# Other double steps for turns and routing, the last two sequences summed on chip, and an earlier bias for the last tiles

**Trace summary.** One profiled execution on the slowest core, in us unless ns is written; L12 is line 12 of the kernel. 1 busy time (PEld: TensorE's weight loads), 2 busy tenths in 40 slices (PEclk: granted clock), 3 DMA queues, 4 the chain that ended last, 5 costly groups with the idle time before them and its releaser, 6 DMA issues.

```text
span 1142.2 us, 29597 instructions
## 1 busy us (share of the span) xinstructions
PE 1084.7 (95%) x9116; PEld 943.5 (83%) x9116; DVE 775.0 (68%) x3498; ACT 866.3 (76%) x3118; POOL 590.2 (52%) x560
## 2 busy tenths in 40 slices
PE   6889979998999999999999999999999999999994
PEld 4778868877888888888888888888888888888883
DVE  5765666578677676776776776766767767767762
ACT  2676756677778878878888788788788887887883
POOL 2312217875546776667675555554554455554522
PEclk9999989999999999999999999999999999999997
DMA  9575313311112222222222222422212222222213
GB/s 242 176 224 158 107 47 99 107 25 28 26 22 38 39 39 36 35 27 41 36 37 39 43 29 43 110 40 39 41 24 36 39 41 36 41 29 32 38 18 92
DMA packets 91630, 68.53 MB, mean 60 GB/s; under 512 B 17811, under 2 KB 85037, under 8 KB 91350
## 3 DMA queue, kind: packets, MB, share of 16 engines
q0 software_dynamic: 37936, 23.24, 16.4%
q1 hardware_dynamic: 45222, 39.21, 11.4%
q10 hardware_dynamic: 8320, 4.19, 1.4%
HBM read 39.97 MB, written 34.88 MB: 66 GB/s over the span
## 4 chain that ended last, share of the span: by engine, by line
PE 78%; DVE 7%; ACT 7%; issue 3%; DMA 3%; SPq 1%; DVEq 0%; POOL 0%; ACTq 0%; POOLq 0%
PE p_o L922 13%; PE p_acc L936 8%; PE p_sa L867 7%; PE p_h L758 6%; ACT probs L664 5%; PE p_v L758 4%; PE p_v L760 4%; PE p_v L759 4%; PE p_h L760 4%; PE p_h L759 4%; PE p_sk L872 4%; PE p_qk L993 3%; PE p_sb L867 2%; PE p_qk L758 2%; PE p_qk L759 2%
## 5 line engine op out<-in xcount | busy, mean ns | idle before, releaser
L664 ACT ACTIVATE probs<-masked_s,neg_max 128x256 f32<-128x256 f32 (+1 forms) x1024 | 450.9, 447 | 4.7 <-DVE neg_max L1228 4.5
L566 POOL DMA_INDIRECT sum_dram<-yu,slots x144 | 230.1, 1598 | 243.6 <-DMA sum_dram<-yu,slots 115.4
L1257 DVE TENSOR_TENSOR hgl<-p_h,h 128x256 f32<-128x256 f32 x208 | 88.1, 424 | 203.6 <-ACT h L684 200.9
L553 POOL DMA_INDIRECT xu<-xn_dram,slots x144 | 146.7, 1018 | 114.9 <-PE p_o L978 73.8
L684 ACT ACTIVATE h<-p_h 128x256 f32<-128x256 f32 x208 | 77.9, 375 | 165.3 <-PE p_h L760 165.3
L664 ACT ACTIVATION_READ_ACCUMULATOR probs<-masked_s,neg_max 128x1 f32 x1024 | 197.7, 193 | 0.0
L922 PE MATMUL p_o<-probs,vs 128*64 128x256 f32 (+1 forms) x2048 | 194.7, 332 | 2.6 <-ACT aT L696 1.8
L922 PEld LDWEIGHTS p_o<-probs,vs 128*64 128x64 f32 x2048 | 127.2, 136 | 56.2 <-issue 3.4
L872 PE MATMUL p_sk<-qk 64*128 64x128 f32 x1024 | 168.5, 285 | 0.0
L542 POOL DMA_INDIRECT slots_dram<-pairs,slot_row x128 | 126.7, 989 | 60.6 <-issue 37.2
L872 PEld LDWEIGHTS p_sk<-qk 64*128 64x128 f32 x1024 | 142.4, 187 | 5.0
(11 more groups left out here) (195 smaller groups left out, 2703.4 us busy)
## 6 DMA issues: line engine op xcount, KB each, us to landing
xnT_dram<-xnT SPq DMA_DIRECT2D x32, 256.0 KB, 2.6
xT<-xnT_dram SPq DMA_DIRECT2D x30, 256.0 KB
xg<-in_L_attn_source SPq DMA_DIRECT2D x16, 256.0 KB, 3.2
xs<-in_L_attn_source ACTq DMA_DIRECT2D x8, 512.0 KB, 6.2
xn_dram<-xg SPq DMA_DIRECT2D x16, 256.0 KB, 3.5
sum_dram<-yout POOLq DMA_DIRECT2D x31, 128.0 KB
xu<-xn_dram,slots POOLq DMA_INDIRECT x144
sum_dram<-yu,slots POOLq DMA_INDIRECT x144
```

Source lines behind the costliest of these rows:

```text
L553: pool.indirect_dma_start(out=xu[:, u.r % 2, i, :], out_offset=None, in_=xn_dram[:, :], in_offset=bass.IndirectOffsetOnAxis(ap=slots[:, t, ...
L566: pool.indirect_dma_start(out=sum_dram[:, :], out_offset=bass.IndirectOffsetOnAxis(ap=slots[:, 2 * u.r + i, 0:1].bitcast(U32), axis=0), in ...
L664: ins = act.activation(probs[:, k % 2, x, hh, cols], masked_s[:, x, hh, cols], ACT.Exp, bias=neg_max[:, x, hh, kt:kt + 1], scale=-1.0, acc ...
```

**Starting point.**

| what | before |
| --- | --- |
| median of 3 runs | 1144.99 us (1143.06 to 1145.67) |
| the profiled execution: its own time | 1144.17 us |
| the profiled execution: its span | 1142.2 us |
| TensorE busy | 1084.7 us (95%) |
| VectorE busy | 775.0 us (68%) |
| ScalarE busy | 866.3 us (76%) |
| GpSimd busy | 590.2 us (52%) |

**Task.**

```python
x = L0_attn_source
xn = _layernorm(x, axis=-1)
x = x + _L0_attn_ref(xn, ...) + _L0_ffn_ref(xn, ...)

# attention
q = jnp.einsum('bld,hdk->bhlk', source, Wq) + bq[None, :, None, :]     # k, v alike
scores = jnp.einsum('bhqd,bhkd->bhqk', q, k) / math.sqrt(dk)
attn = jax.nn.softmax(scores + mask, axis=2)                           # axis 2: over the queries
out = jnp.einsum('bhqk,bhkd->bhqd', attn, v)
return heads @ Wc + bc

# experts
logits = xt @ gate_w.T
scores = jax.nn.softmax(logits.astype(jnp.float32), axis=-1)
idx = jax.lax.top_k(scores + gate_b, TOP_K)[1]
weights = jnp.take_along_axis(scores, idx, axis=-1)
cw = jnp.sum(jax.nn.one_hot(idx, E) * weights[..., None], axis=1)
y = jnp.einsum('etf,edf->etd', swiglu(h1 * h3), w2) + b2[:, None, :]
routed = jnp.einsum('te,etd->td', cw, y)
shared = sh @ sw2.T + sb2
return (routed + shared).reshape(inp_shape)
```

**Patch.** The double steps of the turns and of the second half's routing are others. GpSimd adds the routed tiles of the last three double steps that carry such tiles one double step earlier, and VectorE gives them their bias at the head of a double step in place of its later part; in double step 124 the sequence is added ahead of the tiles. Sequence 30 is no longer added in memory: like the last one, it is summed on chip from rows of `sum_dram`, and stored. VectorE's subtraction for a turned group (`split_xnT`) stands behind the second mask part, in place of behind the first.

```diff
--- before.py
+++ after.py
@@ -46,23 +46,28 @@
 
 def seq_added_at(k, end):
 
-    if k == DS * (end - 1) + 2:
-        return end - 2
     return k // DS - 2 if k % DS == 0 and 0 <= k // DS - 2 < end - 2 else None
+
+
+def duo_added_at(k, end):
+
+    u = Duo(k - 3 if k >= DS * (END_R - 1) + 4 else k - 4, end)
+    return u if u.routed else None
 
 
 def order_of_adds(end):
 
     of_tile, of_seq, n = {}, {}, 0
     for k in range(DS * end + 3):
-        if Duo(k - 4, end).routed:
-            for i in range(2):
-                of_tile[Duo(k - 4, end).r, i] = n
-                n += 1
         b = seq_added_at(k, end)
         if b is not None:
             of_seq[b] = n
             n += 1
+        u = duo_added_at(k, end)
+        if u is not None:
+            for i in range(2):
+                of_tile[u.r, i] = n
+                n += 1
     return of_tile, of_seq, n
 
 
@@ -167,7 +172,7 @@
         slots = sb("slots", [P, HALVES * RT, 2], I32)
 
         xT = [sb(f"xT{par}", [P, 2, L], F32R) for par in range(2)]
-        last_sum = sb("last_sum", [P, KT, P])
+        last_sum = sb("last_sum", [P, 2, KT, P])
         yout = [sb(f"yout{par}", [P, KT, P]) for par in range(2)]
 
         qk = sb("qk", [P, 2, 2, L])
@@ -288,12 +293,13 @@
         out_stored = sem("out_stored")
         last_in = sem("last_in")
         last_based = sem("last_based")
-
-        group_turns = (0, 1, 2, 3, 5, 6, 7, 9, 10, 11, 14, 15, 17, 18, 19)
-        w13_turns = (4, 8, 12, 16, 20, 22, 23, 24)
-        w2_turns = (26, 27)
-        max_at, softmax_at, first_at, second_at = (9, 21), (10, 22), (11, 23), (12, 24)
-        count_at, place_at, place_first_at, place_second_at = (13, 25), (13, 25), (14, 26), (15, 27)
+        last_but_one = sem("last_but_one")
+
+        group_turns = (0, 1, 2, 4, 5, 6, 8, 9, 10, 14, 16, 17, 18, 20, 21)
+        w13_turns = (3, 6, 7, 15, 19, 22, 23, 27)
+        w2_turns = (11, 24)
+        max_at, softmax_at, first_at, second_at = (9, 22), (10, 23), (11, 24), (12, 25)
+        count_at, place_at, place_first_at, place_second_at = (13, 26), (13, 26), (14, 27), (15, 28)
 
         def at(table, k, first=0):
             return table.index(k) + first if k in table else None
@@ -474,11 +480,13 @@
             for k in range(LAST):
                 dstep(k)
             sp.wait_ge(added, 16 * adds)
-            sp.dma_start(last_sum[:, :, :], sum_dram[END_R * L:TOKENS].rearrange("(t p) d -> p t d", p=P)).then_inc(last_in, 16)
-            copy_out(TOKENS // HALVES, END_R * L)
-            sp.wait_ge(y_ready, B)
-            sp.dma_start(out_rows[END_R * L:TOKENS].rearrange("(t p) d -> p t d", p=P), yout[(B - 1) % 2][:, :, :]).then_inc(out_stored, 16)
-            sp.wait_ge(out_stored, 48)
+            sp.dma_start(last_sum[:, :, :, :].rearrange("p s t d -> p (s t) d"),
+                         sum_dram[(B - 2) * L:TOKENS].rearrange("(n p) d -> p n d", p=P)).then_inc(last_in, 16)
+            copy_out(TOKENS // HALVES, (B - 2) * L)
+            for b, done in ((B - 2, last_but_one), (B - 1, y_ready)):
+                sp.wait_ge(done, B if b == B - 1 else 1)
+                sp.dma_start(out_rows[b * L:(b + 1) * L].rearrange("(t p) d -> p t d", p=P), yout[b % 2][:, :, :]).then_inc(out_stored, 16)
+            sp.wait_ge(out_stored, 64)
 
 
         @block.gpsimd
@@ -579,15 +587,17 @@
                 e = at(w13_turns, k + 1)
                 if e:
                     fix_w13(e)
+                if seq_added_at(k, B) is not None and k >= DS * END_R:
+                    add_seq(seq_added_at(k, B))
                 for i in range(2):
                     if duo(k + 2).routed:
                         gather(duo(k + 2), i)
                     if i == 1:
                         scatter_slots(1, k, 0, min(1, scatters_at(1, k)))
-                    if duo(k - 4).routed:
-                        add_tile(duo(k - 4), i)
+                    if duo_added_at(k, B):
+                        add_tile(duo_added_at(k, B), i)
                 scatter_slots(1, k, 1, scatters_at(1, k))
-                if seq_added_at(k, B) is not None:
+                if seq_added_at(k, B) is not None and k < DS * END_R:
                     add_seq(seq_added_at(k, B))
                 scatter_slots(0, k, 0, scatters_at(0, k))
 
@@ -1294,22 +1304,26 @@
                 base = out_bias[:, 2, :].unsqueeze(1).to_broadcast([P, KT, P])
                 if b == B - 1:
                     dve.wait_ge(last_based, 1)
-                    base = last_sum[:, :, :]
+                    base = last_sum[:, 1]
                 dve.tensor_tensor(yout[b % 2][:, :, :], p_acc[:, 0:L].rearrange("p (t d) -> p t d", t=KT), base, ALU.add).then_inc(y_ready, 1)
 
-            def base_of_last():
+            def sum_last():
                 dve.wait_ge(last_in, 16)
-                dve.tensor_tensor(last_sum[:, :, :], last_sum[:, :, :], out_bias[:, 2, :].unsqueeze(1).to_broadcast([P, KT, P]),
+                dve.wait_ge(y_ready, B - 1)
+                dve.tensor_tensor(yout[B % 2][:, :, :], yout[B % 2][:, :, :], last_sum[:, 0], ALU.add).then_inc(last_but_one, 1)
+                dve.tensor_tensor(last_sum[:, 1], last_sum[:, 1], out_bias[:, 2, :].unsqueeze(1).to_broadcast([P, KT, P]),
                                   ALU.add).then_inc(last_based, 1)
 
             def dstep(k):
                 u = duo(k)
+                if duo(k - 3).routed and k >= DS * END_R:
+                    add_bias(duo(k - 3))
                 mask_and_max(k, 0)
-                if group_at(k - 1) is not None:
-                    split_xnT(group_at(k - 1))
                 if u.there:
                     unit_product(u, 0)
                 mask_and_max(k, 1)
+                if group_at(k - 1) is not None:
+                    split_xnT(group_at(k - 1))
                 mask_and_max(k, 2)
                 mask_and_max(k, 3)
                 if u.there:
@@ -1345,7 +1359,7 @@
                         place_tiles(h)
                     if k == place_second_at[h]:
                         place_choice(h, 1)
-                if duo(k - 3).routed:
+                if duo(k - 3).routed and k < DS * END_R:
                     add_bias(duo(k - 3))
                 invert_denom(k)
                 scale_values(k)
@@ -1362,7 +1376,7 @@
                     if k == place_second_at[h]:
                         number_tiles(h)
                 if k == LAST + 1:
-                    base_of_last()
+                    sum_last()
                 if k > DS and k % DS == 1:
                     finish(k // DS - 1)
                 if u.there:
```

**Estimate beforehand.** TensorE was taken to bound nearly the whole run (1084.7 of 1142.2 us busy), except the tail and early part. 1144.99 - 8 (tail) - 7 (early part) = 1130 us, with 1124 to 1137 us holding it 8 times in 10.

**Outcome.** New time over old: 0.9861, so faster.

| what | before | after |
| --- | --- | --- |
| median (lowest to highest) | 1145.33 us (1143.06 to 1146.31), 4 runs | 1129.08 us (1127.78 to 1130.21), 4 runs |
| ratio | | 0.9861 (0.9841 to 0.988) |
| the profiled execution: its own time | 1144.17 us | 1128.38 us |
| the profiled execution: its span | 1142.2 us | 1126.5 us |
| TensorE busy | 1084.7 us | 1085.9 us (96%) |

The kernel is 16 us faster. No engine does less work; what went is idle time of TensorE.

What follows compares the result with a forecast made beforehand.

Steps and rivals of the forecast that it cites:

- The two terms: Tail, about -8 us; early part, where turns and routing stall TensorE, -7 us.
- The adds start some 8 us earlier and are one shorter: Tail: sequence 30's add (4.4 us with gap) leaves the chain, which starts some 8 us earlier; adds end near 1120 us.
- The last sum 6.4 us earlier, less 1 us for the bias in front of the masks: Tail: last sum starts about 6.4 us earlier; against it, bias ahead of masks in three double steps, perhaps 1 us.
- The last store, 5.9 us beside the copy, 3 us alone: Kernel's end: the big copy runs ahead of the last store, which falls from 5.9 us to an estimated 3 us.
- Of the early waits, 10.5 us together, 7 us count: Early part: count's 5.7 us wait for logits and five expert inputs' 4.8 us go; 7 of 10.5 us counted.
- The discount of 3.5 us: Early part: VectorE's own work of those double steps remains and becomes the bound, so only 7 of 10.5 us counted.
- The strongest way to the other side: New turns and later second-half routing stall TensorE by 15 to 20 us, giving about 1148 us; chance of slower 0.03.

**Why the prediction was right, point by point.**

The main cause of the measured 16 us is idle time of TensorE taken away in two places. Double steps 12 and 13 together give 8.5 us (25.84 to 17.36 us). In double step 13 the count of the first half no longer waits for logits of a late group, which gives 4.6 us, 1.2 us of it by TensorE's clock (granted 0.75 before, 1.00 after); double step 12 gives 3.9 us, as its expert input no longer waits 2.1 us for a group's subtraction and the group's and the expert's turns left it. In the tail, from double step 124 on, the chain of adds no longer ends behind TensorE and the last store no longer runs beside the big copy to the output, which gives 9.4 us (47.56 to 38.16 us); with only the tail changed it was 9.4 us too. Double steps 14 to 29 take 2.8 us back, and the long middle gives 0.7 us.

**1130 us forecast, 1129.08 us measured: right**, and in direction, range and both places too. The two terms, 8 us for the tail and 7 us for the early part, measured 9.4 and 5.7 us (double steps 1 to 29), or 6.3 us with the 0.7 us of the long middle. The sum is closer than its terms: one was too small and the other too large.

**The adds start some 8 us earlier and are one shorter, so that TensorE's end becomes the bound: right, the head start mis-sized.** Counted from the start of double step 124, the first tile's add is issued 5.0 us earlier, not 8: its bias, at 1092.29 us, stands 0.34 us behind VectorE's last work of the double step before. That was enough. With the bias late again the tail grew by 4.7 us, and with sequence 30 added in memory again by 4.3 us; in both the adds ended later, and the copy, which starts behind them, ran beside the last store again.

**The last sum 6.4 us earlier, less 1 us for the bias in front of the masks: right.** Double step 124 takes 9.31 us in place of 8.24, and falls back to 8.24 with the bias late. The next two take 6.85 and 6.88 us against 6.85 and 6.77: only the first one pays, not all three. Within the tail the last sum begins 40.8 - 35.5 = 5.3 us earlier.

**The last store, 5.9 us beside the copy, 3 us alone: too little.** The 3 us was an estimate with no row behind it; issued when the copy had landed, the store took 1.8 us. From the start of the last sum to the end of the span it was 6.8 us and is 2.7, a gain of 4.1 where 2.9 was counted. With sequence 30 back in memory the last sum began only 0.5 us later, but the end came 4.3 us later, so most of what that add costs comes by way of the store, which then lands 0.7 us behind the copy.

The Trainium skill, "DMA: Bandwidth & Descriptors", in its anatomy of one transfer, says that the fixed cost of a transfer is mostly the time until its write is confirmed, not its setup. For the adds the trace agrees in so far as their time hardly goes with their size: before, a tile of 128x128 took 3.18 to 3.66 us to land in the chain of waits and a sequence of twice the size 3.67 us. That it is the confirmation that takes this time, no run here shows.

**Of the early waits, 10.5 us together, 7 us count: near in size, but not by the working given.** The discount of 3.5 us had no row behind it; double steps 1 to 29 got 5.7 us shorter. The waits that it named did go. The five double steps with the 4.8 us of expert inputs that waited for a group's subtraction (4, 8, 12, 16 and 20) take 46.7 us together in place of 54.4, as the groups' own work left them too, and the one with the count 9.2 us in place of 13.8. But the others of double steps 1 to 29 got 6.6 us longer, as the turns went there and new waits came up. Double steps 1 to 11 show it: two of the waits, 0.7 us each, were in 4 and 8, which got 1.2 us shorter each, and the whole stretch took 92.87 us against 92.88, as TensorE now waits longer in the transposes and gates of the groups. So the reason given, that VectorE's work remains and becomes the bound, holds, but the work also moved, and the clock was left out of the sum (1.2 us in double step 13).

Moving one group's turn so that its logits came late again made double steps 12 and 13 10.05 us longer and the kernel 1137.05 us in place of 1127.07, with the expert turn still away from double step 12. Of this, 4.65 us lie in double step 13 with the count, and 5.4 us in double step 12, where an expert input waited 2.5 us for the subtraction again. In that kernel the matmuls behind the count's wait start 0.21 us apart, those at full clock 0.12 us.

The Trainium skill, "TensorE: Matmul & The Clock Gate", part 1, says that the array's default is half its clock, and activity releases it. The trace agrees: in the 2.35 us behind the 5.65 us wait the granted clock was 0.50, that is 1.2 GHz, and with the wait gone that of the double step is 1.00, that is 2.4 GHz.

**What the prediction didn't price: the subtraction one mask part later.** VectorE masks the scores of a double step in four parts, and the change puts its subtraction for a turned group behind the second part in place of the first. The sum left this out. It costs 2.3 us in double steps 14 to 29: put back, that stretch took 136.80 us in place of 139.13 and the kernel 1127.07 us. With the subtraction late, TensorE's gate waits 1.75 us for it in place of 1.07 in double step 15, and the matmuls behind that wait run at the lower clock (10.49 us against 8.82 for the double step).

**The strongest way to the other side, new stalls from the new turns that outweigh both gains: there, but small.** Double step 6 takes 9.04 us against 11.10, double step 5 10.42 against 7.28; this evens out before double step 12. The second half's routing, one double step later, makes double step 29 longer: 11.89 against 8.03 us. Some 1.5 us of that is the clock, which fell in this execution and not in every one: two others with the same routing took 10.35 us there. But putting the routing back one double step brought the wait into 28 and another into 24, and double steps 14 to 29 took 140.29 us. So that stall goes with VectorE's placement; what it collides with was not resolved.

**What to carry to other kernels.**

When a chain of dependent transfers ends a kernel, look at what is issued behind its end as well: a big copy that starts when the chain ends holds the last small store up, and getting the chain over early gave 4.1 us there beside 5.3 us for the chain itself. A wait of the matmul engine isn't worth its length: with a wait of 5.65 us gone, its double step got 4.6 us shorter, 3.4 us of it idle time, since shorter waits came up in its place, and 1.2 us by the clock of the matmuls behind it. A sum of waits from the profile isn't a sum of gains either: two double steps that lost a wait of 0.7 us each got 1.2 us shorter each, and their neighbours gave all of it back. Only a cut of the span at fixed points of the program shows what is left, and it should be fine enough to keep two waits apart: double steps 12 and 13 taken as one would credit a single wait with 8.5 us.

**What the runs showed of the hardware.**

Whether TensorE's clock falls behind a short wait isn't told by the wait's length here. In double step 15, behind a wait of 1.07 us, the granted clock was 0.84 in the kernel before and 1.00 in the one with the early subtraction and the new tables (9.36 against 7.75 us busy for 71 matmuls). In double step 29, behind a wait of 2.07 us, it was 0.86 in the kernel after, and behind one of 2.05 us it was 1.00 with the bias late (11.89 against 10.35 us). What decides it no run shows. With the new tables, double step 15 took 10.5 to 11.1 us in the four profiled executions with the later subtraction, and 8.8 us in the two with the earlier one. A store of 128 KB took 1.8 us when the copy had landed and 4.4 to 5.9 us when issued beside a copy of 1792 or 1920 KB, and landed 0.4 to 1.1 us behind the copy. The lead-in, with the first loads and the preparation of the weights, is nearly the same program in all kernels and took 40.6 to 45.4 us in eight profiled executions, and its granted clock 1.00 to 0.87, while the stretch from double step 30 to 124 took 798.4 to 799.1 us in all eight.
